# Gate and up of two chunks for the first four tiles made in the front, TensorE transposing the first four tiles of xn

**Trace summary.** How to read it: one execution, slowest core, us unless ns; L and a number is a source line. 1 busy time by engine, 2 the same in 40 slices (tenths; PEclk the granted TensorE clock), 3 DMA queues, 4 the chain that set the end, 5 groups by cost and what they waited for, 6 DMA issues and landing times.

```text
span 749.1 us, 9346 instructions; the slowest of 8 cores (746.1 to 749.1 us)
## 1 busy us (share of the span) xinstructions
PE 738.6 (99%) x3764; PEld 366.3 (49%) x3764; DVE 244.1 (33%) x301; ACT 124.8 (17%) x204; POOL 29.0 (4%) x38
## 2 busy tenths in 40 slices
PE   8999999999999999999999999999999999999997
PEld 3654664664666444444444444444444444444443
DVE  6753020020122111551137211641147111731156
ACT  5776104104100111001110111001110111001100
POOL 2321000000000100000000000000000000000000
PEclk9999999999999999999999999999999999999999
DMA  9997000000600670621024300730043300000037
GB/s 239 245 178 129 1 0 1 1 1 0 97 18 1 95 130 1 107 35 28 1 43 70 58 1 0 113 55 3 0 66 48 56 1 1 0 1 1 1 153 296
DMA packets 33306, 42.58 MB, mean 57 GB/s; under 512 B 26352, under 2 KB 26608, under 8 KB 30960
## 3 DMA queue, kind: packets, MB, share of 16 engines
q0 software_dynamic: 2592, 18.88, 15.9%
q1 hardware_dynamic: 30240, 22.45, 12.5%
q10 hardware_dynamic: 432, 0.66, 0.2%
HBM read 46.17 MB, written 8.39 MB: 73 GB/s over the span
## 4 chain that ended last, share of the span: by engine, by line
PE 94%; DMA 3%; SPq 1%; issue 1%; DVE 1%; POOL 0%; DVEq 0%; POOLq 0%
PE ps L390 22%; PE ps L404 22%; PE ps L440 22%; PE ps L341 12%; PE ps L367 5%; PE ps L363 5%; PE ps L365 5%; DMA xnT<-xntok 2%; SPq L268 1%; DMA x_sb<-x 1%; SPq L262 0%; POOL xntok L287 0%; PE ps L326 0%; PE ps L430 0%; DVE st_bn L561 0%
## 5 line engine op out<-in xcount | busy, mean ns | idle before, releaser
L404 PE MATMUL ps<-xnT,pT_gu 128*128 128x512 bf16 x768 | 173.6, 379 | 0.0
L390 PE MATMUL ps<-xnT,pT_gu 128*128 128x512 bf16 x768 | 173.6, 379 | 0.0
L440 PE MATMUL ps<-ex_hd 128*128 128x512 bf16 x760 | 165.0, 379 | 0.0
L640 DVE TENSOR_TENSOR ex_hd<-scr,ps 128x1024 bf16<-128x1024 f32 x48 | 58.6, 1221 | 279.9 <-ACT scr L542 279.9
L646 DVE SCALAR_TENSOR_TENSOR x_sb<-ps,x_sb 128x1024 f32<-128x1024 f32 x95 | 115.7, 1224 | 41.4 <-PE ps L440 41.4
L404 PEld LDWEIGHTS ps<-xnT,pT_gu 128*128 128x128 bf16 x768 | 75.1, 98 | 90.6
L390 PEld LDWEIGHTS ps<-xnT,pT_gu 128*128 128x128 bf16 x768 | 75.2, 98 | 90.5
L440 PEld LDWEIGHTS ps<-ex_hd 128*128 128x128 bf16 x760 | 74.4, 98 | 89.7
L542 ACT ACTIVATE scr<-ps 128x1024 f32<-128x1024 f32 x48 | 49.2, 1024 | 413.4 <-PE ps L404 413.4
L341 PE MATMUL ps<-pT_gu,xnT 128*128 128x512 bf16 (+1 forms) x584 | 114.0, 357 | 1.9 <-DMA xnT<-xntok 1.9
L341 PEld LDWEIGHTS ps<-pT_gu,xnT 128*128 128x128 bf16 x584 | 57.5, 99 | 55.9 <-issue 2.8
(11 more groups left out here) (32 smaller groups left out, 125.4 us busy)
## 6 DMA issues: line engine op xcount, KB each, us to landing
o<-x_sb SPq DMA_DIRECT2D x15, 512.0 KB, 2.8
x_sb<-x SPq DMA_DIRECT2D x14, 512.0 KB, 5.9
pT_gu<-wg POOLq DMA_DIRECT2D x6, 1024.0 KB, 10.2
pT_gu<-wu POOLq DMA_DIRECT2D x6, 1024.0 KB, 16.4
ex_hd<-wd POOLq DMA_DIRECT2D x6, 1024.0 KB, 10.1
x_sb<-x ACTq DMA_DIRECT2D x2, 256.0 KB, 4.6
x_sb<-x SPq DMA_DIRECT2D x2, 256.0 KB, 4.5
xnT<-xntok SPq DMA_TRANSPOSE x16, 4.7
```

The costliest lines, as they stand in the source:

```text
L390: te.matmul(gate[:, q * 512:(q + 1) * 512], wg_sl(b, dc, hcb), xnT_sl(dc, th * 1024 + q * 512, 512), start=(dc == 0), stop=(dc == NDC - 1))
L404: ins = te.matmul(up[:, q * 512:(q + 1) * 512], wu_sl(b, dc, hcb), xnT_sl(dc, th * 1024 + q * 512, 512), start=(dc == 0), stop=(dc == NDC ...
L440: ins = te.matmul(out[:, q * 512:(q + 1) * 512], hact_sl(hcb, tt * 128, 128), wd_sl(b, hcb, q * 512, 512), start=(hcb == 0), stop=(hcb == ...
L640: v.tensor_tensor(out=hact_sl(hcb, th * 1024, 1024), in0=e32_sl(idx), in1=unit2((2 * idx + 1) % 4), op=ALU.mult).then_inc(s_hact, 1)
```

**Starting point.**

| | us |
|---|---|
| median of 3 runs (750.17 to 751.66) | 751.55 |
| the profiled execution | 750.76 |
| its span on the slowest core | 749.1 |
| TensorE matmuls busy | 738.6 (99%) |
| VectorE busy | 244.1 (33%) |
| ScalarE busy | 124.8 (17%) |
| GpSimd busy | 29.0 (4%) |

**Computes.**

```python
def attn(x):                       # x: layernormed input, 2048 x 1024 per core
    logp = log_softmax(x)
    p = exp(logp)
    neg_ent = sum(p * logp, -1)
    cross = einsum('bid,bjd->bij', p, logp)
    attn = softmax(-(neg_ent[:, :, None] - cross))
    return einsum('bij,bjd->bid', attn, x)

def ffn(x, w_gate, w_up, w_down):  # int32 weights, each scaled by 1/127
    h = silu(x @ wg.T) * (x @ wu.T)          # hidden size 3072
    return h @ wd.T

xn = layernorm(x)
out = x + attn(xn) + ffn(xn, w_gate, w_up, w_down)
```

**Modification.** Steps are counted by k, one for each tile. Four tiles of xn (t < 4) are transposed by TensorE and evacuated by ScalarE. For these four tiles, gate and up of the first two chunks of block 0 are computed in steps 1 to 4 into four PSUM banks (2, 3, 6, 7), copied into `scr` when p of the last tiles is made, and turned into `hact` after attention tile 12. In block 0, passes 0 and 2 then compute only the second 512 of their 1024 tokens. The weights for this come as an extra input of 2 x 1 MB in int32, loaded by GpSimd's queue with conversion to bf16 into the places of x(14) and x(15). Loads of x(2) and later are issued by GpSimd instead of SyncE, x(14) only once the early products are done. The filler falls from 24 + 8 + 8 matmuls to 18. Score units use two PSUM banks up to step 5 and three after that, where they had four; p is transposed into one bank where it had two.

```diff
-WARM = {-1: 24, 1: 8, 2: 8}
+AHEAD = 2
+AHEAD_BANK = [(2, 3), (6, 7)]
+TA = XEARLY * 128
+AHEAD_AT = {1: ([], [(0, 0)]), 2: ([(1, 0)], [(0, 1)]),
+            3: ([(1, 1)], [(2, 0), (2, 1)]), 4: ([(3, 0)], [(3, 1)])}
+WARM = 18
...
-        keys = NT if k > NT else max(k - 1 if k <= 6 else k - 2, 0)
+        keys = NT if k > NT else max(k - 1 if k <= XEARLY + 1 else k - 2, 0)
...
-SCORE_BANK = [(0, 1, 6, 7)[n % 4] if n < NEARLY else n % 2
+NTHIRD = sum(len(UNITS_AT[k]) for k in range(XEARLY + 2))
+XN_BANK, P_BANK = 5, 4
+SCORE_BANK = [n % 2 if n < NTHIRD or n >= NEARLY else (XN_BANK, 0, 1)[n % 3]
               for n in range(len(UNITS))]
...
         @block.gpsimd
+            load_x(2)
+            g.wait_ge(s_xh[0][0], 16)
+            g.wait_ge(s_xh[0][1], 16)
+            load_ahead(0)
+            load_x(3)
             for t in range(NT):
+                if t == 1:
+                    load_ahead(1)
                 g.wait_ge(s_nmr, t + 1)
                 g.tensor_scalar(
                     out=xtok_sl(t, 0, D), in0=xs(t),
                     ...
+                if t + 4 < NT:
+                    load_x(t + 4)
...
+            def transp_xn(t):
+                te.wait_ge(s_xnc, t + 1)
+                if t >= 1:
+                    te.wait_ge(s_xnTe, t)
+                for dc in range(NDC):
+                    o = XN_BANK * 1024 + dc * 128
+                    ins = te.transpose(ps_bf[:, o:o + 128],
+                                       xtok_sl(t, dc * 128, 128), sb_id[:, :])
+                ins.then_inc(s_xnTr, 1)
+
+            def ahead(t, c):
+                if c == 0:
+                    te.wait_ge(s_xnTe, t + 1)
+                if t == 0:
+                    te.wait_ge(s_wa[c], 16)
+                for gu in range(2):
+                    out = bank(AHEAD_BANK[c][gu])[:, t * 128:(t + 1) * 128]
+                    for dc in range(NDC):
+                        ins = te.matmul(out, wa_sl(c, gu, dc * 128, 128),
+                                        xnT_sl(dc, t * 128, 128),
+                                        start=(dc == 0), stop=(dc == NDC - 1))
...
             def gate_up(b, ps_no):
...
+                qs = (1,) if b == 0 and hcb < AHEAD and th == 0 else (0, 1)
                 for dc in range(NDC):
-                    for q in range(2):
+                    for q in qs:
...
             for k in range(NT + 2):
...
                 if 1 <= k <= EARLY:
                     transp_p(k - 1)
+                front, behind = AHEAD_AT.get(k, ([], []))
+                for t, c in front:
+                    ahead(t, c)
+                if k < XEARLY:
+                    transp_xn(k)
+                for t, c in behind:
+                    ahead(t, c)
                 for _u in range(units - before):
                     score(n)
                     n += 1
-                warm(WARM.get(k, 0))
```

More of the change, by code:

```diff
@@ L33 @@
 EARLY = 8
-WARM = {-1: 24, 1: 8, 2: 8}
+XEARLY = 4
+AHEAD = 2
[4 more added lines that the diff above has]
+WARM = 18
 QUARTERS = 10
@@ L100, in build_nc @@
     wd_hbm = nc.dram_tensor("wd", [NBLK * 128, HBLK * D], I32,
+                            kind="ExternalInput").ap()
+    wa_hbm = nc.dram_tensor("wa", [128, AHEAD * 2 * D], I32,
                             kind="ExternalInput").ap()
@@ L146, in build_nc @@
         s_pTd = [sem("pT_in%d" % t) for t in range(NT)]
+        s_wa = [sem("ahead_in%d" % c) for c in range(AHEAD)]
         s_gu = [sem("gu_in%d" % b) for b in range(2)]
@@ L159, in build_nc @@
         s_ate = sem("att_ev")
+        s_upa = sem("up_ahead_ev")
+        s_ha = sem("h_ahead")
         s_hact = sem("hact")
@@ L169, in build_nc @@
         s_m1e = sem("score_ev")
+        s_xnTe = sem("xnT_ev")
+        s_gta = sem("gate_ahead_ev")
+        s_sila = sem("silu_ahead")
         s_silu = sem("silu")
         s_pTr = sem("p_tr")
+        s_xnTr = sem("xn_tr")
+        s_ahd = sem("gateup_ahead")
         s_m1 = sem("score")
@@ L202, in wu_sl, with wa_sl, gate_a, up_a @@
             return pT_gu[:, o:o + 128]
+        x_bf = x_sb[:, :].bitcast(BF16)
+        def wa_sl(c, gu, c0, n):
+            o = (NT - AHEAD) * 2 * D + (c * 2 + gu) * D + c0
+            return x_bf[:, o:o + n]
+        def gate_a(c):
+            return scr[:, c * D:c * D + TA]
+        def up_a(c):
+            return scr[:, c * D + TA:c * D + 2 * TA]
         def hact_sl(hcb, t0, n):
@@ L227, in att_bank @@
             return 2 + 3 * (ii % 2)
-        def tr_p_bank(t):
-            return (4 + t % 2) * 1024
         def dc_view(ap, t):
@@ L244, in _ @@
                              in_=x_r[:, t, 0:512]).then_inc(s_xh[t][0], 16)
[L246 to L258, removed]
             for k in range(NT + 1):
@@ L265, in _ @@
                         transpose=True).then_inc(s_pTd[k - 1], 16)
-                if k < NT:
+                if XEARLY <= k < NT:
                     sy.wait_ge(s_xnc, k + 1)
@@ L270, in _ @@
                         transpose=True).then_inc(s_xnTd[k], 16)
-                if k + 5 < NT:
-                    load_x(k + 5)
             for tt in range(NT - 1):
@@ L284, in _, with load_ahead, load_x @@
         def _(g):
+            def load_ahead(c):
+                o = c * 2 * D
+                g.dma_start(out=wa_sl(c, 0, 0, 2 * D),
+                            in_=wa_hbm[:, o:o + 2 * D]).then_inc(s_wa[c], 16)
+            def load_x(t):
+                if t == NT - AHEAD:
+                    g.wait_ge(s_ahd, 1)
+                g.dma_start(out=xs(t), in_=x_r[:, t, :]).then_inc(s_x[t], 16)
+            load_x(2)
[3 more added lines that the diff above has]
+            load_x(3)
             for t in range(NT):
+                if t == 1:
+                    load_ahead(1)
                 g.wait_ge(s_nmr, t + 1)
@@ L313, in _ @@
         def _(te):
[L314 to L318, removed]
             def transp_p(t):
                 te.wait_ge(s_pc, t + 1)
-                if t >= 2:
-                    te.wait_ge(s_pTe, t - 1)
+                if t >= 1:
+                    te.wait_ge(s_pTe, t)
                 for dc in range(NDC):
-                    o = tr_p_bank(t) + dc * 128
+                    o = P_BANK * 1024 + dc * 128
                     ins = te.transpose(ps_bf[:, o:o + 128],
@@ L328, in transp_p @@
                 ins.then_inc(s_pTr, 1)
+            def transp_xn(t):
+                te.wait_ge(s_xnc, t + 1)
+                if t >= 1:
+                    te.wait_ge(s_xnTe, t)
[15 more added lines that the diff above has]
+                                        start=(dc == 0), stop=(dc == NDC - 1))
+                if (t, c) == (XEARLY - 1, AHEAD - 1):
+                    ins.then_inc(s_ahd, 1)
             def score(n):
                 j, t0, nt = UNITS[n]
-                te.wait_ge(s_xnTd[j], 16)
+                if j < XEARLY:
+                    te.wait_ge(s_xnTe, j + 1)
+                else:
+                    te.wait_ge(s_xnTd[j], 16)
                 for t in new_tiles(n):
@@ L339, in score @@
                     te.wait_ge(s_m1e, score_before(n) + 1)
+                elif SCORE_BANK[n] == XN_BANK:
+                    te.wait_ge(s_xnTe, XEARLY)
                 for dc in range(NDC):
@@ L356, in attend @@
                     te.wait_ge(s_pTe, EARLY)
+                if ii < AHEAD:
+                    te.wait_ge(s_gta, ii + 1)
+                    te.wait_ge(s_upa, ii + 1)
                 if ii == 1:
@@ L413, in down @@
                     te.wait_ge(s_wd[b % 2], (b // 2 + 1) * 16)
+                    if b == 0:
+                        te.wait_ge(s_ha, AHEAD)
                     te.wait_ge(s_hact, last - 1)
@@ L447, in _ @@
             te.wait_ge(s_const, 3)
-            warm(WARM[-1])
+            for _i in range(WARM):
+                te.matmul(bank(7), ex_sl(1, NT - 1, 0, 128),
+                          ex_sl(1, NT - 1, 0, 512), start=True, stop=True)
             te.wait_ge(s_id, 16)
@@ L494, in exp_tile, with evac_xnT @@
                              accum_out=st_s[:, t:t + 1]).then_inc(s_exp, 1)
+            def evac_xnT(t):
+                a.wait_ge(s_xnTr, t + 1)
+                a.activation(dc_view(xnT[:, :], t), tr_view(XN_BANK * 1024),
+                             AF.Copy).then_inc(s_xnTe, 1)
             def neg_lse(t):
@@ L511, in evac_score @@
                              bias=st_nls[:, j:j + 1]).then_inc(s_m1e, 1)
-            for t in range(2):
-                a.dma_start(out=xs(t)[:, 512:1024],
-                            in_=x_r[:, t, 512:1024]).then_inc(s_xh[t][1], 16)
+            a.dma_start(out=xs(0)[:, 512:1024],
+                        in_=x_r[:, 0, 512:1024]).then_inc(s_xh[0][1], 16)
+            a.dma_start(out=sb_id[:, :], in_=id_hbm[:, :]).then_inc(s_id, 16)
+            a.dma_start(out=xs(1)[:, 512:1024],
+                        in_=x_r[:, 1, 512:1024]).then_inc(s_xh[1][1], 16)
             a.wait_ge(s_const, 1)
@@ L524, in _ @@
                     rstd(k)
```

(47 more changed lines are left out.)

**Predicted.** TensorE, busy for 99% of the span, was taken to bound the kernel. Of 9.0 us added to the front about 4.5 are hidden: +4.5, then -7.2 later, near -2.7 us, giving 749.0 us, range 745.5 to 753.0.

**After the run.** The kernel now needs 1.4% more time.

The changed kernel took 761.35 us (median of 6 runs), the kernel before 751.61 us: the ratio is 1.0142, with a 95% interval of 1.0114 to 1.0170. It is slower by 10.7 us (1.42% of 751.6). The profiled execution took 762.23 us. (Two of the six runs of before were disturbed and ended at 801 and 878 us; they are in its median but not in the ratio, from which the 10.7 us is taken.)

A forecast was written before the change was run, and what follows sets the result against it.

The forecast's parts named there:

- the sum: Whole kernel: +4.5 us in the front, -7.2 us later, near -2.7 us; faster given 0.62.
- x(4) might come 2 us later: Front: x(4) comes perhaps 2 us later, after TensorE has stood before the second chunk's weights until about 17 us.
- Of the 9.0 us about 4.5 us are hidden, +4.5 in the front: Front: 128 matmuls and 32 transposes add about 9.0 us; about 4.5 us fall into TensorE's filler or idle time.
- the sum had 1.8 us: Front: TensorE's 32 added transposes of xn, priced at 0.44 us for each eight, before any hiding.
- the size that was allowed for the banks: Front: score banks fall from four to two, then three; 1.5 us of stalls allowed for that.
- The saving in gate and up: First gate and up passes: 32 matmuls of 512 columns removed, 0.226 us each, 7.2 us, all on the path.
- The wait for the second chunk's weights: Front: TensorE, in order, stands before these weights until about 17 us, as they come by the software queue.
- The rival way that the prediction named: Front: long weights wait, half clock, two score banks; nothing hidden, 2 us added: 9.0 + 2 - 7.2, about 755 us; slower 0.16.

**Why the prediction was wrong.**

**The main cause of the outcome is the queue that loads x.** With x(2) and later back on SyncE's queue and all the rest of the change kept, the kernel took 753.5 us and not 761.4. With x on a queue of its own, single DMA transposes of p or xn land late: one of p after 15.9 us, where none in the kernel before took over 7.4 us. VectorE, ScalarE and TensorE wait behind them in turn, and the slowest of eight cores sets the time. Late weights come from the same move: the second slowest core (756.9 us) had no long transpose, but its TensorE stood until 23.79 us for the second chunk's weights and then ran at about half the clock; with x on SyncE's queue no core began these products after 20.9 us. The same loads on ScalarE's queue gave 761.2 us, and that part alone, in the kernel before, 755.4 us.

Why a transpose is held up is not shown. The two kinds of work are unequal. Up to 90 us on the slowest core of the changed kernel, SyncE's queue, nearly all transposes, moved 5.77 MB in 21,408 packets, 270 bytes each; GpSimd's queue moved 8.39 MB in 2,304 packets, 3.6 KB each. The Trainium skill, "DMA: Bandwidth & Descriptors", section "Queues, rings and completion order", says that each DMA engine takes turns between the queues that have work, a whole packet at a time. By that rule, if the packets that the profile counts are these, transposes in small packets on a queue of their own would wait for a large packet of x at every turn, while one queue takes both in the order of issue. The traces agree in direction: the longest p transpose of a kernel took 6.3 to 7.4 us with one queue for x and transposes, 13.7 to 15.9 us with two. They do not agree to the end: on the slowest core, before the long transpose landed at 72.0 us, x's queue moved 14 packets between 69 and 71 us and none in the next, while SyncE's queue moved 195 to 436 a microsecond, against 1,075 in the one after. Why that stretch was slow, and why only some transposes on some cores are hit, is open.

**The step that failed first: the sum had no term for moving the loads of x.** The prediction costed matmuls and the early weights, and of x it said only that x(4) might come 2 us later. The effect is 7.9 us. Loads of x and transposes were both in SyncE's order before; the prediction did not ask what they would do to each other on two queues.

**"Of the 9.0 us about 4.5 us are hidden, +4.5 in the front" was wrong even without that.** The 9.0 us are the matmuls and transposes that the change adds to the front; half of them were to run in time that TensorE spends idle or on filler. With x back on SyncE the front still ended 10.0 us later (attention at 87.5 us, before at 77.5), so on balance nothing was hidden, and 10.0 less the 6.6 saved is a loss of 3.4 us where the sum had a gain of 2.7. The idle time was not used up but grew: the idle times in TensorE's timeline before attention sum to 5.2 to 7.0 us a core in the kernel before and to 9.1 to 10.5 us in this form. The pieces measured are these. TensorE's transposes of xn, alone in the kernel before, moved attention by 4.3 us, where the sum had 1.8 us, before anything was hidden. Seen beside it, but not parted by a run: the first tiles came later (xn(1) 13.4 us in place of 11.0), and the clock fell to half behind the idle time. Fewer banks, less filler and the order of score units that goes with them added about 1.5 us, the size that was allowed for the banks. The early products added 4.2 us for 7.2 us of matmuls, so that 3.0 us of them were hidden.

**The saving in gate and up was right in kind and somewhat too large.** The prediction had 7.2 us for 32 matmuls; the part behind the start of attention fell by 6.6 us. The early products by themselves are worth keeping: without them the form with x on SyncE took 755.6 us, with them 753.5.

**The wait for the second chunk's weights was seen, and not its cause.** The prediction had TensorE standing until about 17 us; in the changed kernel the wait ended between 19.98 and 23.79 us on the eight cores, 0.49 to 3.33 us long. With x on SyncE's queue it was 1.6 us at most. The rival way that the prediction named (a long wait for these weights, half the clock, two banks, nothing hidden, about 755 us) comes near to what the second slowest core shows, at 756.9 us. It did not contain the long transposes, which made the slowest core, and its time is 6 us short of the kernel's.

**What to carry to other kernels.**

Where one queue carries both transposes and plain loads, its order is part of the schedule: before a load is moved to another queue, look at which transposes will then run beside it, and read the longest landing and not the median (here the median of p's transposes was 4.0 us on the slowest core and 4.1 us on one of the fastest, the longest 15.9 and 7.7). A program on eight cores is timed by its slowest one, so a long transfer on one core in eight is enough: in all six runs the slowest core's span was 758.5 to 762.8 us, while the best core's was 750.1 to 752.0 us. And a change of several parts wants a price for each: here the early products gained about 2 us, while the transposes by TensorE lost 4 and the queue of x 8, which the total hides.

**What the runs showed of the hardware.**

- A DMA transpose of one 128 x 1024 bf16 tile landed 3 to 7.4 us after its issue in the kernels with x on the same queue, and on the worst core after 13.7 to 15.9 us when x was loaded by GpSimd's or ScalarE's queue. On the slowest core of the changed kernel the issue of the longest one also held SyncE's sequencer for 6.26 us, where in the kernel before no issue for p took over 2.2 us.
- With a load of 32 KB (the identity) between two loads of x on ScalarE's queue, and x(2) on another queue, VectorE waited for the second of the two on 8 of 8 cores in each of five kernels (0.7 to 3.4 us), and on none in two kernels without that load. In one with x(2) behind them on ScalarE's queue it waited on 4 of 8. This was read from the traces, not isolated.
- Filler matmuls meant to bridge a gap came too late once the gap was ahead of them: behind 2.79 us of idle time eight of them took 3.62 us at half the clock, where they took 1.89 us at the full clock, and the next transpose of p stood behind them.
